# A second wait for GpSimd inside each group of eight indirect transfers, in all four layers of a graph network

**Profile.** How to read it: one execution, slowest core, us unless ns; L and a number is a source line. 1 busy time by engine, 2 the same in 40 slices (tenths; PEclk the granted TensorE clock), 3 DMA queues, 4 the chain that set the end, 5 groups by cost and what they waited for, 6 DMA issues and landing times.

```text
span 5128.7 us, 59031 instructions
## 1 busy us (share of the span) xinstructions
PE 2491.5 (49%) x9128; PEld 1184.3 (23%) x9128; DVE 3829.6 (75%) x10273; ACT 1147.1 (22%) x2521; POOL 3463.2 (68%) x3644
## 2 busy tenths in 40 slices
PE   0000426667992000014444444456777777739992
PEld 0000212213882000002111111123333333313331
DVE  3655699987999976536777777755788788889993
ACT  1222002221882045411222222220000000013331
POOL 4677577762777777777777777756777777725562
PEclk9999997777996555557776777778899999969996
DMA  9996015672322256625888888837999999938980
GB/s 366 408 403 217 9 61 210 223 203 92 102 54 51 54 188 201 176 70 192 280 281 286 293 276 286 288 125 250 307 310 308 313 309 312 307 112 311 332 318 22
DMA packets 474031, 1142.15 MB, mean 223 GB/s; under 512 B 131213, under 2 KB 251029, under 8 KB 431340
## 3 DMA queue, kind: packets, MB, share of 16 engines
q1 hardware_dynamic: 167594, 579.38, 31.8%
q10 hardware_dynamic: 174402, 344.99, 18.5%
q0 software_dynamic: 131968, 217.09, 15.1%
HBM read 661.79 MB, written 476.95 MB: 222 GB/s over the span
## 4 chain that ended last, share of the span: by engine, by line
POOL 22%; PE 21%; DVE 19%; DMA 18%; issue 16%; ACT 2%; DVEq 2%; ACTq 1%; POOLq 0%; SPq 0%
POOL arena L731 21%; DMA arena<-tab,ring 8%; DMA arena<-pairs 7%; PE psum L1384 6%; PE psum L1385 5%; PE psum L1466 4%; PE psum L1294 2%; PE psum L1282 2%; DVE arena L2416 1%; DVE psum L1830 1%; DVE arena L1765 1%; DVE psum L1824 1%; DVE arena L1839 1%; DVE arena L2115 1%; DVE arena L2207 1%
## 5 line engine op out<-in xcount | busy, mean ns | idle before, releaser
L731 POOL DMA_INDIRECT arena<-tab,ring x2352 | 2278.0, 969 | 717.3 <-issue 699.6
L1384 PE MATMUL psum<-arena,ident 128*128 128x512 f32 x1176 | 734.1, 711 | 813.6 <-DMA arena<-tab,ring 622.7
L1765 DVE SCALAR_TENSOR_TENSOR arena<-arena,ns 128x64 f32<-128x64 f32 (+2 forms) x2351 | 867.4, 369 | 219.3 <-ACT arena L1021 91.9
L773 POOL DMA_INDIRECT weights<-arena x784 | 759.2, 968 | 306.0 <-issue 276.5
L1385 PE MATMUL psum<-arena,ident 128*128 128x512 f32 x1176 | 686.7, 669 | 0.0
L1384 PEld LDWEIGHTS psum<-arena,ident 128*128 128x128 f32 x1176 | 248.9, 224 | 1198.6 <-issue 990.5
L843 POOL TENSOR_TENSOR arena<-arena,score 128x256 f32<-128x256 f32 x294 | 232.6, 816 | 246.6 <-issue 123.9
L1466 PE MATMUL psum<-arena,ident 128*128 128x512 f32 x784 | 362.0, 608 | 54.0 <-DVE arena L2416 53.7
L2324 DVE SCALAR_TENSOR_TENSOR arena<-psum,rowb 128x1024 f32<-128x1024 f32 x196 | 239.0, 1219 | 197.6 <-PE psum L1385 197.0
L1581 DVE SCALAR_TENSOR_TENSOR arena<-arena,psum 128x128 f32<-128x128 f32 x784 | 218.1, 342 | 199.1 <-ACT psum L890 198.6
L1385 PEld LDWEIGHTS psum<-arena,ident 128*128 128x128 f32 x1176 | 259.0, 220 | 351.8 <-issue 351.8
(11 more groups left out here) (417 smaller groups left out, 4201.6 us busy)
## 6 DMA issues: line engine op xcount, KB each, us to landing
put<-zero SPq DMA_DIRECT2D x98, 1040.0 KB
arena<-put SPq DMA_DIRECT2D x98, 1040.0 KB, 7.4
arena<-pairs ACTq DMA_DIRECT2D x98, 1024.0 KB, 10.9
spill<-arena ACTq DMA_DIRECT2D x98, 1024.0 KB
arena<-spill SPq DMA_DIRECT2D x98, 1024.0 KB, 7.9
state<-arena ACTq DMA_DIRECT2D x147, 512.0 KB, 4.3
weights<-zero SPq DMA_DIRECT2D x32, 1600.0 KB, 24.5
arena<-weights SPq DMA_DIRECT2D x32, 1600.0 KB, 7.8
```

Of the source, the lines that this page charges most:

```text
L731: pool.indirect_dma_start(out=rows[:, h, k, :], out_offset=None, in_=table[:, :], in_offset=bass.IndirectOffsetOnAxis(ap=ring[:, h, word + ...
L773: pool.indirect_dma_start(out=weights0[:, :], out_offset=bass.IndirectOffsetOnAxis(ap=words0[:, g, k:k + 1], axis=0), in_=words0f[:, g, K ...
L1384: pe.matmul(place, lhsT=ident[:, :], rhs=rows_of[0][:, s, columns, 0:width], start=True, stop=False)
L1765: beats.add(dve.scalar_tensor_tensor(out=rows[:, s, k, :], in0=before, scalar=mark(ns, g, k), in1=rows[:, s, k, :], op0=ALU.mult, op1=ALU. ...
```

**Timings so far.**

- Median of 3 runs: 5130.69 us
- Profiled execution, its own time: 5130.47 us
- Its span: 5128.7 us
- Busy: VectorE (DVE) / GpSimd (POOL) / TensorE (PE) / ScalarE (ACT): 75% / 68% / 49% / 22%
- Gathers, L731: count, busy, idle before: 2352, 2278.0 us, 717.3 us (699.6 of it "issue")
- Scatters of layer 0, L773: count, busy, idle before: 784, 759.2 us, 306.0 us (276.5 of it "issue")
- TensorE's wait for gathered rows, L1384: 813.6 us idle before, 622.7 us ended by the gathers' transfers
- First and last start of L773 / of L731: 36.7 to 1127.7 us / 1281.8 to 4521.2 us

**Computes.**

```python
edge_index = jnp.stack([src, dst])
h = jnp.maximum(_layernorm(x, axis=-1), 0.0)
x = x + _L0_gnn_ref(h, edge_index, edge_weight, edge_weight_n2, ...)   # weight by similarity of the two ends, segment sum
h = jnp.maximum(_layernorm(x, axis=-1), 0.0)
x = x + _L1_gnn_ref(h, edge_index, edge_type_8, ...)    # attention with 8 relations: h[src] @ W[r], softmax per target, segment sum
h = jnp.maximum(_layernorm(x, axis=-1), 0.0)
x = x + _L2_gnn_ref(h, src, dst, ...)                   # relu([x_s, x_e] @ We1) @ We2 as a gate; segment sum and segment max; MLP
h = jnp.maximum(_layernorm(x, axis=-1), 0.0)
x = x + _L3_gnn_ref(h, edge_index, ...)                 # 4 heads: leaky_relu(xl[src] + xr[dst]) . att, softmax, segment sum; batch norms; MLP
```

**Modification.** GpSimd gets a second wait in each group, ahead of the group's third transfer (k = STEP_IN = 2). Layer 0, windows 6 and on: until `tallied` has reached 6 per group past group 42, at most 99. Layer 1: until SyncE has issued the store of the group before; SyncE counts its stores in a new semaphore, `spilled`. Layers 2 and 3: until VectorE has filled all eight columns of the group before. The last four groups of layer 1's gathers are unrolled.

```diff
+STEP_IN = 2
...
-        tab_out = sem("tab_out")
+        tab_out, spilled = sem("tab_out"), sem("spilled")
...
             def spill1a(g, s, use):
                 sp.wait_ge(got[s], use * 16 * K + 16 * K)
                 sp.dma_start(group_rows(spill1, g), g1[:, s, :, :]).then_inc(kept[s], 16)
+                sp.sem_inc(spilled, 1)
...
-            def gather(n, table, rows, word, h):
+            def gather(n, table, rows, word, h, *paced):
 
                 for k in range(K):
+                    if paced and k == STEP_IN:
+                        ready(*paced)
                     pool.indirect_dma_start(out=rows[:, h, k, :], out_offset=None, in_=table[:, :],
...
                     for k in range(K):
+                        if w >= 6 and k == STEP_IN:
+                            ready((tallied, min(NG + 1, 6 * (g - 6 * GW))))
                         pool.indirect_dma_start(out=weights0[:, :], ...
...
-                gather("1a", tab1, g1, M_REL, s)
-            quads(pool, gather1)
+                gather("1a", tab1, g1, M_REL, s, (spilled, min(g, NG - 4) if isinstance(g, int) else g))
+            quads(pool, gather1, apart=4)
...
-                gather("2", tab2, g2, M_SRC, s)
+                gather("2", tab2, g2, M_SRC, s, (filled2, g * K))
...
-                gather("3a", tab3, g3, M_SRC, s)
+                gather("3a", tab3, g3, M_SRC, s, (filled3, g * K))
```

**Estimate beforehand.** The prediction took GpSimd's own back-to-back stream of indirect transfers to bound the kernel where the change acts. It summed 5131 + 23 (layer 0) + 15 (layer 1) + 15 (layers 2 and 3) = 5184 us, and predicted 5180, range 5140 to 5235.

**After the run.** The edit cost 0.62% of the run time.

The changed kernel takes 5163.78 us (median of 10 runs, 5154.44 to 5168.17), the kernel before, on the same chip, 5128.47 us (10 runs, 5122.84 to 5143.46). The ratio is 1.0062, with a 95% interval of 1.005 to 1.0074: about 35 us slower. The profiled execution has a span of 5164.9 us, 36.2 us more than before.

The account below looks back on a forecast made before the run.

Parts of the forecast that it names:

- That GpSimd's stream of transfers bounds: GpSimd's back-to-back indirect transfers bound where the change acts; it removes none, so it can only stop them or leave them alone.
- Layer 0, +23 us: Group 43's third scatter waits about 23.4 us for VectorE's edge counts; later waits are free, nothing gives it back: +23 us.
- Layer 1, +15 us (0 to 50): Gathers' wait for SyncE's store count is just met, costing 0.1 to 0.2 us a group over 94 groups: +15 us.
- Layers 2 and 3, +15 us: VectorE's fills usually end before the next group's third gather, but some waits will bind: +15 us for both layers together.
- the extra for late gathers: In layers 2 and 3, late gathers delay TensorE, VectorE's sums and so the fills; part of the +15 us together.
- The rival: Spacing gathers eases collisions in layers 1 to 3 beyond the waits' cost, ending at 5105 us; faster by over 0.5%: 0.10.

**Why the prediction was right on the whole and wrong in its parts.**

The forecast was 5180 us in a range of 5140 to 5235, and slower; measured were 5163.78 us, a ratio of 1.0062 (1.005 to 1.0074). The direction came out for one of the reasons given, a wait in layer 1 that is met just too late; that the number came so close is luck, since the terms for layers 0, 2 and 3, which measured nothing, made up for the one for layer 1, which was too small.

**The main cause.** The loss is the wait in layer 1 for SyncE's store of the group before, which binds in most groups of a stream that is on the critical path. With that wait and its count alone the kernel takes 5164.0 us for 5129.0; with everything else of the change but without it, 5121.4. It does not cost by being there: asked for one store less, with the same instructions, it takes 5132.3 us. It costs because the store has to start within 2.55 us of the group's last gather, and it starts after 2.6 us in the quiet parts of the layer, after about 3.1 us in 270 us of it where the DMA engines are 68% busy, and up to 10 us late behind two bulk transfers of 6272 KB. That makes 3.1 + 17.1 + 18.0 = 38 us of longer gaps in the changed kernel, where the layer's gathers take 1020.3 us for 981.7. With 3.75 us more room (the wait ahead of the sixth transfer) only the two bulk stops are left, and the kernel takes 5140.3 us.

**That GpSimd's stream of transfers bounds, so that a stop in it can only cost: right in layer 1, wrong as a general sentence.** The argument was that the gathers run back to back, 699.6 of 717.3 us of idle time being issue gaps. That held for layer 1's gathers, whose delay of 38.6 us reached the end nearly whole (36.2 us of span). Being busy without a break does not by itself mean being on the critical path, as layer 0 shows.

**Layer 0, +23 us: this step failed.** GpSimd's wait for the edge counts was sized well: 24.49 us of idle time for 23.4 forecast, and the last scatter started 25.3 us later. But the forecast said that "nothing gives the 23.4 back", since the scatters run on to 1127.7 us and the read of a tile of the matrix that they fill stands in the chain right behind, at 1129.53. Layer 1 started at 1282.0 us for 1281.8. The read at 1129.53 in the trace before was not released by the last scatter, which landed only at 1148.80. The reads that need it came at 1164.10 and later, so 15.3 us of the delay fell into slack. The rest, some 9 us, did reach VectorE: it now waits 9.67 us for the last scatter. It is made good by a wait of 11.05 us on one slow tile read that the kernel before has and the changed one has not, so that VectorE's last eight passes began at 1181.37 us for 1181.63. With this exchange the stop cost nothing; its cause stays open, and without it the stop would have cost about 10 us (an estimate, from the 9.67 us).

**Layer 1, +15 us (0 to 50): right mechanism, too small.** The step was that SyncE's count comes just in time, at 0.1 to 0.2 us a group. I had the landing of 2.4 us and the store at 2.6 us right, and put SyncE's count, which releases GpSimd, at 0.44 us after the store's start, 0.7 us ahead of need "unless GpSimd needs more than 0.7 us from release to start". It needs about that: from the store's start to the gather's are 1.20 us, which is 0.76 us from the assumed count. So the margin was not 0.7 us but slightly under zero, and the quiet groups pay 0.1 us, as forecast. The rest was missed: I took the quiet stretch at 1700 us for the whole layer. The stretch behind 1855 us (17.1 us up to the layer's end) and the two bulk transfers (18.0 us) were both in the trace before, as stores a median of some 3 us behind the last gather, and as two stores 1.5 us apart at 1302 us.

On the page "Perfetto Trace Analysis" of the Trainium skill (section "DMA Instruction — SWDGE (GPSIMD)") the profiler's end for such a transfer is the end of its descriptor generation and not of the data movement. The traces agree: the busy time of a gather is 0.94 us, while the last gather of layer 1 landed 2.39 us after its start (before), and the group whose last gather began at 1836.40 was stored 10.88 us after it, behind a bulk transfer, with the same 0.94 us shown (after).

**Layers 2 and 3, +15 us: wrong, nothing.** I expected some waits for VectorE's fills of the group before to bind. All 75 of them that ended a gap did so at the usual 0.30 us, and the layers' gathers take 998.4 and 1008.9 us for 998.9 and 1010.1. The reading that the fills end about a microsecond before the need was enough; the extra for late gathers had no row behind it.

So the sum 5131 + 23 + 15 + 15 had 38 us in layers 0, 2 and 3 that were not there, and 20 us to 24 us too little in layer 1 (35 to 38.6 measured): 5184 for 5164. The errors have opposite signs, and their nearly cancelling is luck. The rival, that spacing the gathers eases collisions by more than the waits cost, fell: the mean gather takes 968 ns for 969. Its 5105 us didn't follow from its own terms either: 60 us off the sum of 5184 make 5124.

**What to carry to other kernels.**

A wait for "the group before has landed and been passed on", put into a stream of transfers that bounds the kernel, turns every late landing into lost time: take the tolerance that the ring of buffers gives (here four groups, 40 us) and ask what is left of it after the change (two transfers, 2.55 us to the store). Compare that with the landing in the worst stretch of the stage, not in a quiet one, and look for bulk transfers on the same DMA engines; one group more of room made the cost vanish. And before a stop is charged to the end, look up when the last of the delayed results lands and when it is first used: in layer 0 these were 15.3 us apart. How long the same engine waits behind its stretch doesn't tell: GpSimd waited 110 us there for work that itself needed its scatters, and a stop of 24 us was enough to make them late.

**What the runs showed of the hardware that I had not expected.**

- An indirect transfer of GpSimd whose wait was not yet met starts about 0.8 us after its release: 0.79 us behind VectorE's count in layer 0, and 1.20 us behind the start of SyncE's store, which itself takes 0.34 us, in layer 1. A wait that is met in time leaves the gap at 0.30 us: with nearly all of layer 1's waits met, the kernel takes 5132.3 us for 5129.0, the same within the noise.
- A single transfer of 6272 KB on another queue delays small gathers for its whole length, about 19 us, while GpSimd still shows 0.94 us for each of them. By the landings in the changed kernel's trace, of the gathers begun from 1827.63 us on, one each 1.25 us, the first three landed at about 1836, 1840 and 1845, and the other five of their group by 1847, behind the end of the bulk transfer (18.7 us after its issue at 1827.15).
- The last scatter of four-byte elements landed 20.2 us after its start (1152.95 to 1173.18 us), and 21.1 us in the kernel before (1127.67 to 1148.80), where the median that the profile gives for these scatters is 5.4 us. Why it took so long is not settled by these runs.
